# A four-layer graph network on one core: layer 2's finish in pairs of tiles, the softmax from PSUM, and a meeting without GpSimd

**Profiler page.** The page is one execution under the profiler, slowest core; times in us unless marked ns, Lnnn a source line. Parts: engine busy times, 40 slices in busy tenths (PEclk is TensorE's granted clock), DMA queues, the critical chain, the costliest instruction groups (busy, mean ns, idle before and its releaser), DMA issues.

```text
span 3137.8 us, 14576 instructions
## 1 busy us (share of the span) xinstructions
PE 642.9 (20%) x3384; PEld 478.2 (15%) x3385; DVE 1318.7 (42%) x1864; ACT 496.7 (16%) x463; POOL 2204.8 (70%) x2299
## 2 busy tenths in 40 slices
PE   5521130001410000001788860101000700000001
PEld 5411110001300000001567640000000500000001
DVE  8788875102210000008466642333244505354455
ACT  2200007111100000001100022223233211221220
POOL 0177777777677777777777777777777367777774
PEclk7665565555555555555899885555555555555555
DMA  9311125212255766755355424323233132323232
GB/s 321 111 25 14 14 26 110 52 33 63 60 52 53 63 61 59 65 52 61 99 133 135 133 48 64 117 90 127 90 109 100 35 59 72 90 72 90 72 88 53
DMA packets 195217, 248.82 MB, mean 79 GB/s; under 512 B 138475, under 2 KB 149324, under 8 KB 187605
## 3 DMA queue, kind: packets, MB, share of 16 engines
q0 software_dynamic: 74048, 114.24, 19.9%
q1 hardware_dynamic: 63046, 104.46, 10.2%
q10 hardware_dynamic: 58064, 29.51, 8.4%
HBM read 154.12 MB, written 93.93 MB: 79 GB/s over the span
## 4 chain that ended last, share of the span: by engine, by line
POOL 51%; issue 18%; DVE 2%; DMA 1%; ACT 0%; DVEq 0%; POOLq 0%; ACTq 0%
POOL l1g_rows L766 13%; POOL l2g_rows L766 13%; POOL l3g_rows L766 12%; POOL ep_rows L1266 11%; POOL l2t_res L2332 1%; POOL l3t_res L2696 1%; DMA ep_rows<-recp,entd 1%; DVE l3g_banks L2643 0%; DVE l3g_banks L2667 0%; ACT l3g_banks L2601 0%; DVE l3g_banks L2664 0%; DVE l3g_dot L2650 0%; DVEq L2649 0%; POOL rowsd L1230 0%; POOL ep_rows L1275 0%
## 5 line engine op out<-in xcount | busy, mean ns | idle before, releaser
L811 POOL DMA_INDIRECT l0g_rows<-in_rec_s,ents x440 | 428.1, 973 | 138.5 <-issue 133.8
L766 POOL DMA_INDIRECT l2g_rows<-tab,ep_rows x440 | 417.1, 948 | 134.1 <-issue 134.1
L766 POOL DMA_INDIRECT l1g_rows<-tab,srct x440 | 416.6, 947 | 134.1 <-issue 134.1
L766 POOL DMA_INDIRECT l3g_rows<-tab,others x440 | 415.1, 943 | 134.1 <-issue 134.1
L1266 POOL DMA_INDIRECT ep_rows<-recp,entd x352 | 347.9, 988 | 107.3 <-issue 107.3
L1469 DVE TENSOR_TENSOR l1s_A<-l1s_A,l1s_mk 110x4096 f32<-110x4096 f32 x1 | 4.4, 4420 | 536.9 <-ACT l1s_A L1446 536.9
L1724 PE MATMUL l1a_pa<-l1a_g,l1a_wt 128*128 x1296 | 170.2, 291 | 0.0
L1724 PEld LDWEIGHTS l1a_pa<-l1a_g,l1a_wt 128*128 128x128 f32 x1296 | 159.7, 203 | 24.3 <-issue 24.3
L2269 DVE COPY l2g_mix<-l2g_q 128x64 f32<-128x64 f32 x11 | 2.5, 228 | 317.6 <-ACT l2g_mix L2230 317.6
L2641 DVE COPY l3g_banks<-l3g_q 128x65 f32<-128x65 f32 x12 | 2.7, 228 | 306.2 <-ACT l3g_banks L2601 305.8
L2702 PE MATMUL l3t_nmp<-ident,l3t_nmb 128*64 128x128 f32 x2 | 0.7, 444 | 579.0 <-DVEq L2719 579.0
(11 more groups left out here) (575 smaller groups left out, 2453.1 us busy)
## 6 DMA issues: line engine op xcount, KB each, us to landing
l1a_g<-g SPq DMA_DIRECT2D x54, 390.0 KB
recp<-ep_rows ACTq DMA_DIRECT2D x11, 1320.0 KB, 6.0
g<-l1g_rows ACTq DMA_DIRECT2D x10, 1430.0 KB, 24.8
sums<-l0s_sums SPq DMA_DIRECT2D x10, 1408.0 KB
sums<-l2o_sums SPq DMA_DIRECT2D x9, 1408.0 KB
sums<-l3o_sums SPq DMA_DIRECT2D x9, 1408.0 KB, 5.3
rowsd<-ep_rows POOLq DMA_DIRECT2D x8, 1452.0 KB, 6.4
ep_rows<-rowsd SPq DMA_DIRECT2D x8, 1452.0 KB, 6.6
```

The lines of the kernel that those rows point to most:

```text
L766: nc.gpsimd.indirect_dma_start(out=ring.rows[:, s, j, :], out_offset=None, in_=table, in_offset=bass.IndirectOffsetOnAxis(ap=index(b, s, j ...
L811: nc.gpsimd.indirect_dma_start(out=rows[:, j, :], out_offset=None, in_=K.a["rec_s"], in_offset=bass.IndirectOffsetOnAxis(ap=K.by_src.ent[: ...
```

**Starting point.**

| what | value |
|---|---|
| median of 3 runs | 3139.75 us (3135.68 to 3143.22) |
| the profiled execution | 3139.58 us, span 3137.8 us |
| GpSimd (POOL) busy | 2204.8 us, 70% |
| VectorE (DVE) busy | 1318.7 us, 42% |
| TensorE (PE) busy | 642.9 us, 20% |
| ScalarE (ACT) busy | 496.7 us, 16% |
| chain that ended last | POOL 51%, issue 18%, DVE 2%, DMA 1% of the span |
| DMA | 248.82 MB, mean 79 GB/s |

**Task.**

```python
edge_index = jnp.stack([src, dst])
h = jnp.maximum(_layernorm(x), 0.0)
x = x + _L0_gnn_ref(h, edge_index, edge_attr_32, ...)   # sum, max, mean by row; two-layer MLP
h = jnp.maximum(_layernorm(x), 0.0)
x = x + _L1_gnn_ref(h, edge_index, ...)                 # 8-head attention:
    # logits = leaky_relu(a_src[src] + a_dst[dst], 0.2)
    # e = exp(logits - seg_max[dst]); alpha = e / denom[dst]
    # out = segment_sum(h[src] * alpha, dst).mean(heads) + bias
h = jnp.maximum(_layernorm(x), 0.0)
x = x + _L2_gnn_ref(h, edge_attr_64, ..., src, dst)
    # messages = silu([edge, sender, receiver] @ W1_msg + b1_msg) @ W2_msg + b2_msg
    # new = silu([node, segment_mean(messages)] @ W1_upd + b1_upd) @ W2_upd + b2_upd
h = jnp.maximum(_layernorm(x), 0.0)
x = x + _L3_gnn_ref(h, edge_index, edge_weight, edge_weight_n2, ...)
    # Wh = h @ W + b; edges weighted by cosine similarity, summed by row
```

**Modification.** Three parts. (1) The clearing of semaphores moves from a meeting of all engines to SyncE, in a step that GpSimd doesn't take part in; GpSimd waits for the semaphore `renewed` ahead of layer 1's gathers. Some gather semaphores keep their counts and are used again from a base. (2) The softmax reads the turned scores from PSUM on VectorE, head by head, with no copy by ScalarE; the long operations over eight heads are cut by head, and the clearing of `acc` into 20 pieces. (3) Layer 2's finish and its own share handle two node tiles at a time on 128 partitions, with the 64x64 weights twice on the diagonal of a 128x128 matrix, so each group of four tiles has two columns of blocks in place of four.

```diff
@@ -61,6 +61,20 @@
 LAST = ((0, 24), (24, 12), (36, 8))
 GROUPS = [(w, min(4, NT - w)) for w in range(0, NT, 4)]
 NG = len(GROUPS)
+PAIRS = [(2 * i, min(2, NT - 2 * i)) for i in range((NT + 1) // 2)]
+
+
+def pairs_of(group):
+
+    w, n = group
+    return (n + 1) // 2, D * min(n, 2)
+
+
+def pair_cols(t, w, n, k):
+
+    return t[:, w + 2 * k:w + min(2 * k + 2, n), :].rearrange("p w d -> p (w d)")
+
+
 SIDE = NBLK
 CARRY_AT = (2, 4)
@@ -170,12 +183,20 @@
                     layer3_tail(K, T)
 
-def renew_semaphores(K):
-
-
-    K.nc.clear_and_free_semaphores([s for s in K.semaphores if s not in K.rows.sems])
-    K.nc.all_engine_barrier()
-    K.semaphores = list(K.rows.sems)
+def renew_semaphores(K, sp):
+
+
+    kept = {k.num for k in K.rows.sems + K.recent}
+    old = [k for k in K.semaphores if k.num not in kept]
+    nums = sorted(k.num for k in old)
+    first = nums[0]
+    for n, after in zip(nums, nums[1:] + [-1]):
+        if after != n + 1:
+            sp.sem_clear(range(first, n + 1))
+            first = after
+    for k in old:
+        K.nc.release_semaphore(k)
+    K.semaphores = K.rows.sems + K.recent
 
 class Step:
@@ -1206,11 +1233,18 @@
         def put(v, w, ps):
             return v.tensor_copy(tab[:, w, D + 1:D + 17], ps)
-        tab1_stored = ph.sem("tab1_stored")
+        tabled, renewed, past = K.rows.tabled, K.rows.renewed, K.rows.past
         def send(sp, ws):
-            sp.dma_start(K.tab1.rearrange("(w p) r -> p w r", p=P)[:, ws, :], tab[:, ws, :]).then_inc(tab1_stored, 16)
-        node_dense(K, "t1m", K.hn, D, None, 2 * H, None, None, None, put, w1d=V, send=send, stored=tab1_stored)
+            sp.dma_start(K.tab1.rearrange("(w p) r -> p w r", p=P)[:, ws, :], tab[:, ws, :]).then_inc(tabled, 16)
+        node_dense(K, "t1m", K.hn, D, None, 2 * H, None, None, None, put, w1d=V, pool_ahead=True, send=send)
+        with Step(nc, True) as block:
+            @block.sync
+            def _(sp):
+                sp.wait_ge(past, 1)
+                renew_semaphores(K, sp)
+                sp.wait_ge(tabled, 16 * NG)
+                sp.sem_inc(renewed, 1)
 
 class EdgeRows:
@@ -1242,6 +1277,8 @@
                 pool.wait_ge(K.rows.ordered, 1)
                 K.edges.wait_stored(pool)
                 pool.sem_inc(ring.begun, 1)
+            else:
+                pool.sem_inc(K.rows.past, 1)
             for c in range(first, first + n):
                 s, j = c // TB % RING, c % TB
                 nc.gpsimd.indirect_dma_start(
@@ -1350,6 +1387,8 @@
     with Step(nc, meet=False) as block:
         @block.gpsimd
         def _(pool):
+            pool.wait_ge(K.rows.renewed, 1)
+
             def ready(b, s, it):
                 if it:
                     pool.wait_ge(kept[s], it)
@@ -1404,10 +1443,10 @@
         tot = ph.sb("tot", [H, CP])
         shf = ph.sb("shf", [H, CP])
         ini = ph.sb("ini", [CP, 2, H])
-        bank = [ph.ps(f"bank{i}") for i in range(4)]
+        bank = [ph.ps(f"bank{i}") for i in range(5)]
         small = ph.ps("small")
-        turned, moved, got, made, crossed, ready, expd, begin, begun = ph.sems(
-            "turned", "moved", "got", "made", "crossed", "ready", "expd", "begin", "begun")
+        turned, taken, got, made, crossed, ready, expd, begin, begun = ph.sems(
+            "turned", "taken", "got", "made", "crossed", "ready", "expd", "begin", "begun")
         with Step(nc, True) as block:
             @block.gpsimd
             def _(pool):
@@ -1422,10 +1461,10 @@
                 for s in range(RING):
                     pe.wait_ge(K.l1.kept[s], NBLK // RING)
                 for r in range(2 * H):
-                    if r >= 4:
-                        pe.wait_ge(moved, r - 3)
+                    if r >= 5:
+                        pe.wait_ge(taken, r - 4)
                     for g in range(4):
-                        lt = nc.tensor.transpose(bank[r % 4][0:CP, g * P:(g + 1) * P], K.atp[:, g::4, r], K.ident[:, :])
+                        lt = nc.tensor.transpose(bank[r % 5][0:CP, g * P:(g + 1) * P], K.atp[:, g::4, (r + H) % (2 * H)], K.ident[:, :])
                     lt.then_inc(turned, 1)
                 pe.wait_ge(made, 1)
@@ -1441,9 +1480,6 @@
             @block.scalar
             def _(act):
-                for r in range(2 * H):
-                    act.wait_ge(turned, r + 1)
-                    nc.scalar.copy(A[:, r, :], bank[r % 4][0:CP, :]).then_inc(moved, 1)
                 for h in range(H):
                     act.wait_ge(ready, h + 1)
                     nc.scalar.activation(F[:, h, :], F[:, h, :], ACT.Exp).then_inc(expd, 1)
@@ -1463,19 +1499,22 @@
                 v.drain()
                 v.tensor_copy(mr[:, 0:W - 1], mb[:, 1:W])
                 v.tensor_scalar(mr[:, W - 1:], mr[:, W - 1:], BIG, None, ALU.mult)
-                dve.wait_ge(moved, 2 * H)
+                v.drain()
+                for h in range(H):
+                    dve.wait_ge(turned, h + 1)
+                    v.tensor_tensor(A[:, H + h, :], bank[h % 5][0:CP, :], mk[:, :], ALU.mult).then_inc(taken, 1)
+                v.drain()
                 dve.wait_ge(got, 16)
-
-                v.tensor_tensor(A[:, H:, :], A[:, H:, :], mk[:, :].unsqueeze(1).to_broadcast([CP, H, W]), ALU.mult)
-                v.drain()
                 for h in range(H):
                     v.tensor_tensor_scan(A[:, H + h, :], K.keepc[:, :], A[:, H + h, :], first[0:CP, D + 9 + h:D + 10 + h], ALU.mult, ALU.add)
                 v.drain()
-                v.tensor_tensor(A[:, 0:H, :], A[:, 0:H, :], A[:, H:, :], ALU.add)
-                v.drain()
-                v.scalar_tensor_tensor(A[:, 0:H, :], A[:, 0:H, :], 0.2, A[:, 0:H, :], ALU.mult, ALU.max)
-                v.drain()
-
+                for h in range(H):
+                    dve.wait_ge(turned, H + h + 1)
+                    v.tensor_tensor(A[:, h, :], bank[(H + h) % 5][0:CP, :], A[:, H + h, :], ALU.add).then_inc(taken, 1)
+                v.drain()
+                for h in range(H):
+                    v.scalar_tensor_tensor(A[:, h, :], A[:, h, :], 0.2, A[:, h, :], ALU.mult, ALU.max)
+                v.drain()
                 for h in range(H):
                     v.tensor_tensor_scan(F[:, h, :], mb[:, :], A[:, h, :], -BIG, ALU.min, ALU.max)
                 v.drain()
@@ -1653,8 +1692,8 @@
                 v.memset(T.W[:, :, :], 0.0)
                 v.memset(T.b2[:, D:], 0.0)
                 v.drain().then_inc(T.blank, 1)
-                for i in range(4):
-                    v.memset(K.acc[:, i * ACC_W // 4:(i + 1) * ACC_W // 4, :], 0.0)
+                for i in range(20):
+                    v.memset(K.acc[:, i * ACC_W // 20:(i + 1) * ACC_W // 20, :], 0.0)
                 dve.wait_ge(T.biased, 16)
                 v.tensor_tensor(K.x[:, :, :], K.x[:, :, :], T.bias[:, :].unsqueeze(1).to_broadcast([P, NT, D]), ALU.add)
@@ -2174,42 +2225,50 @@
...
             @block.tensor
             def _(pe):
-                pe.wait_ge(shared, 16)
+                pe.wait_ge(shared, 48)
                 for t, (w, n) in enumerate(GROUPS):
+                    m, rows = pairs_of((w, n))
                     if t:
                         pe.wait_ge(moved, 2 * t - 1)
-                    for k in range(n):
-                        lt = nc.tensor.transpose(turn[0:D, k * P:(k + 1) * P], K.hn[:, w + k, :], K.ident[:, :])
+                    for k in range(m):
+                        lt = nc.tensor.transpose(turn[0:rows, k * P:(k + 1) * P], pair_cols(K.hn, w, n, k), K.ident[:, :])
                     lt.then_inc(turned, 1)
                     pe.wait_ge(moved, 2 * t + 1)
-                    nc.tensor.matmul(own[0:D, 0:n * P], T.v[D:, :], share[:, w * P:(w + n) * P], start=True, stop=False)
-                    nc.tensor.matmul(own[0:D, 0:n * P], T.Wn[:, :], at[:, 0:n * P], start=False, stop=True).then_inc(projected, 1)
+                    if n > 1:
+                        nc.tensor.matmul(own[:, 0:m * P], T.v[:, :], T.shares[:, w * D:w * D + m * P], start=True, stop=False)
+                    else:
+                        nc.tensor.matmul(own[0:rows, 0:P], T.v[0:1, 0:rows], T.share24[:, :], start=True, stop=False)
+                    nc.tensor.matmul(own[0:rows, 0:m * P], T.Wn[0:rows, 0:rows], at[0:rows, 0:m * P], start=False, stop=True).then_inc(projected, 1)
@@ -2377,15 +2434,18 @@
                         if u >= 2:
                             pe.wait_ge(joined, u - 1)
                         pe.wait_ge(moved, u + 1)
-                        nc.tensor.matmul(pb[u % 2][0:D, 0:n * P], T.Wr[:, :], at[:, u % 2, 0:n * P], start=True, stop=True).then_inc(first, 1)
+                        m, rows = pairs_of(GROUPS[u])
+                        nc.tensor.matmul(pb[u % 2][0:rows, 0:m * P], T.Wr[0:rows, 0:rows], at[0:rows, u % 2, 0:m * P],
+                                         start=True, stop=True).then_inc(first, 1)
                     if t >= 2:
                         u = t - 2
```

(86 more changed lines are left out.)

62 lines of the change are left out of this document (30 added, 32 removed).

**After the run.** The kernel now needs 0.81% less time.

| what | before | after |
|---|---|---|
| median | 3141.26 us (4 runs) | 3115.57 us (4 runs, 3113.99 to 3117.0) |
| ratio of the runs | | 0.9919, 95% interval 0.9905 to 0.9934 |
| profiled execution, span | 3139.58 us, 3137.8 us | 3117.0 us, 3115.1 us |
| GpSimd's wait before layer 1's gathers | 11.01 us | none |
| GpSimd busy with the 352 later edge gathers | 347.9 us | 339.9 us |

The account below looks back on a forecast made before the run. The prediction took GpSimd issuing one indirect gather after another to set the time. Its terms, 10 us (meeting), 8 us (softmax) and 7.5 us (layer 2's finish), sum to 25.5 us, giving 3114 us, range 3104 to 3126.

Parts of the forecast that it names:

- The meeting: Before layer 1's gathers: GpSimd idles 11.01 us; clearing on SyncE and waiting for one count only give about 10 us back.
- The softmax: Gathers beside long VectorE operations lose 10.5 us; adds reading PSUM and everything cut small give 8 us back.
- the 4.83 us gather: In the softmax: one gather takes 4.83 us beside the 2.77 us clearing of the sums, counted in the 10.5 us lost.
- ScalarE's copies in the softmax: Their removal shortens the softmax by some 8 us, but GpSimd runs past it; it only keeps layer 2's table in time.
- Layer 2's finish: GpSimd waits 48.9 us for the third table; pairs of node tiles give 7.5 us back together.
- while the gathers last: In layer 2's finish: the gathers set the pace, so pairs give back only 2 us.
- behind the norm: In layer 2's finish: TensorE sets the pace, VectorE waits 6.7 us; half the transposes and matmuls save 5 to 6 us.
- the 0.3 us between two gathers: Over the whole kernel: GpSimd is 70% busy, and nearly all the rest is this pause.
- The way to a slower kernel: Slow clears on SyncE, finer VectorE work slowing more gathers, layer 2's table late: about 3150 us; chance of slower 0.02.

**Why the prediction was right in its sum and wrong in one step.**

The forecast was 3114 us, 25.5 us less than before, from three terms; 3115.57 us was measured, 25.7 us less by the medians and 22.7 us by the two profiled spans. GpSimd issues one gather after another and sets the time. The main cause of the outcome is that it lost two hindrances: the meeting of all engines, worth 9.7 us, and gathers held up beside VectorE operations that are long and read both inputs from SBUF, worth 8.0 us of their busy time. Of the rest, 2.33 us are a wait for a DMA that was absent, 3.9 us come from layer 2's finish, and 1.05 us were lost again during layer 2.

The meeting: the forecast took 10 us for GpSimd not being part of it. Right. GpSimd's wait of 11.01 us ahead of layer 1's gathers is gone, its store there starts 9.98 us earlier, and with the meeting put back alone the wait was 11.40 us and the time 11.6 us higher by the ratios.

The softmax: the forecast took 8 us of the 10.5 that three slow gathers lost, two beside VectorE operations of 4.42 us and one beside the clearing of the sums. The stretch gave 10.25 us, 8.0 of it in the gathers' busy time, and the other 2.33 us a wait for a DMA ahead of an edge store, which nobody had counted. That wait was absent in the changed kernel and between 0 and 0.8 us in six more kernels, each with some part of the change taken back or altered, so it is partly chance. With the leaky ReLU in one piece again and the clearing in 4 instead of 20, a gather took 4.79 us and another 4.81, and the gathers 7.4 us more in all. So cutting works as forecast, but the length of an operation is only half of the mechanism. In the kernel before, a product of the same 4.42 us, whose second input lay in PSUM, had three gathers of 0.94 us each beside it. The Trainium skill (SBUF — State Buffer, "SBUF: two separate sides") says that VectorE and GpSimd share a port pair, which an instruction gets for its whole length while the other engine blocks, and that VectorE takes it in a 2-port mode or, against a GpSimd operation that reads SBUF, with two inputs in SBUF. The trace agrees: a gather ends 0.8 us after a VectorE operation of 4.42 us with both inputs in SBUF, and none takes over 1.04 us beside eight shorter ones of the same work (1.46 us at most in the other runs that have them).

In one thing the forecast read the softmax wrongly. It put the 4.83 us gather down to the 2.77 us clearing beside it. But beside the first three clearings, as long as the last, gathers took 0.94 to 0.97 us, and the slow one ended 0.8 us behind the addition to x that follows the last clearing (1512.90 against 1512.09). The addition is still whole, and a gather beside it still takes 3.02 us. Cutting the clearing did help: this gather took 3.02 to 3.05 us in the six kernels that clear in 20 pieces and 4.81 to 4.83 us in the two that clear in 4. The forecast also expected some 8 us from ScalarE's copies in the softmax, off GpSimd's path; from GpSimd's gather of the softmax's first row to VectorE's last subtraction it took 7.0 us less (78.1 against 85.1).

Layer 2's finish: here a step failed. The forecast took 2 us while the gathers last and 5 to 6 us behind the norm, where it had TensorE set the pace, 7.5 us in all. The arithmetic gained even more: up to the norm's end 3.7 us (23.93 to 20.27 us from the last gather), and from there to ScalarE's last square root 6.5 us (17.0 to 10.5). The reading that VectorE waited 6.7 us for TensorE was true, and those waits did go. But GpSimd waits for the stored table, and from ScalarE's last square root to its next gather it was 14.3 us instead of 8.0. So the part behind the norm brought GpSimd next to nothing (25.0 us before, 24.8 after), and its wait fell by 3.9 us and not 7.5. What took the gain back are the stores of layer 3's table, 2.5 MB in pieces of 260 and 520 bytes, which take 22.7 us from the first issue to GpSimd's next gather whether the groups of four node tiles come every 2.9 us or every 1.5 us. With a third of these bytes and half of these packets stored earlier, the wait fell from 45.0 to 35.1 us with pairs and from 49.7 to 44.6 us without: pairs are worth 9.5 us then, 4.6 with all stores. Sending the same stores from two queues left the time where it was. The forecast never put the stores beside the new pace of the groups, though the trace before could have warned it. There the stores kept the 16 DMA engines busy for 14.4 us (46.3% of 31 us). Of the 14.8 us from the first store to ScalarE's last square root the forecast took out 5 to 6 us, so by an estimate from these numbers only 9 to 10 us were left for them.

That the sum came so near is in part luck. The medians of before and after differ by 25.7 us where the two profiled spans differ by 22.7, and the 2.33 us of the absent wait made up for part of the 3.6 that layer 2's finish fell short. One reading of the forecast was too strong: it called nearly all of GpSimd's idle time the 0.3 us between two gathers, but these sum to 693 of 933 us, and 132 us more are one wait near the start for VectorE's sorting. No term of the sum rests on it. The way to a slower kernel that the forecast named, with slow clears on SyncE, more gathers held up and a late table for layer 2, did not occur: the clears on SyncE were done before GpSimd came, and layer 2's table was in time (the gather at 1859.83 us had waited 0.30 us, the usual pause between two).

**What to carry to other kernels.**

When one engine's issue sets the time, look for what stops that engine rather than for busy time elsewhere: a meeting it need not attend, and VectorE operations that are long in one piece and read both inputs from SBUF. Cut in eight, such an operation cost VectorE 0.6 us more (5.04 against 4.42) and gave GpSimd back 3.75 us at one gather (1.04 against 4.79). Before making a stage that ends in stores faster, take the time for which the stores keep the DMA engines busy and divide it by the time that the stage will have: if it comes near one, store less, in longer pieces or earlier, and only then speed up the arithmetic. A wait read off one engine is worth no more than the slack of whatever stands behind it.

**What the runs showed of the hardware that was not expected.**

The stores of 128 partitions by 520 and by 260 bytes slow each other down once several are in flight. In the changed kernel they reached 274 GB/s at first, and then 85 to 204, mostly 100 to 150 GB/s, once several groups were queued; the same packets kept the engines busy for 22.0 us, against 14.4 before. With the 260-byte ones gone the peaks were 294 to 299 GB/s to the end, and the rest took 5.8 us of the engines at either pace. A share of nine tenths stands in the DMA view beside 294 GB/s as beside 109, so a full share doesn't tell the rate. The Trainium skill (DMA: Bandwidth & Descriptors, "Why small descriptors are slow (HBM only)") says that each packet bears a fixed overhead inside the engine, which weighs on a 256-byte one by about a quarter; that would slow every burst alike, and here the first bursts are fast, so it doesn't explain the drop. Whether the mixture of the two sizes does or the number of packets in flight, no run tells; the cause is open.

A VectorE operation with two SBUF inputs seems to hold a gather back already while it waits behind another. In the kernel with the clearing in 4 pieces the gather began at 1490.34 us, the addition only at 1492.58, when a gather of the usual 0.94 us would have been over; it ended 0.8 us after the addition, at 1495.15. Beside the earlier clearings, which another clearing follows, gathers were not slowed. It would also explain why this gather is 1.8 us shorter where the last clearing is. No run took the addition away, so this is a reading and not shown.
